# Seven buffers for kept rows, a longer first dispatch with work in it, and two score banks handed to the results

## What was changed

`kept` has seven buffers instead of six, used in turn over all batches; the first layer may run to batch FIRST[g] + 8, slot 8, instead of FIRST[g+1] + 1, slot 8, which for the first group is one batch further. After ROWS the first dispatch has 11 steps instead of 3, the later ones 1 instead of 3. Once the first layer has no more score tiles, every engine starts the turns of the result banks afresh on four banks, the two `mb` and the two halves of `sc[0]`.

```diff
+KEPT = GROUP + 1
...
-REST_B, REST_R = 1, 3
+REST_B, REST_R = 1, (11, 1, 1)
...
-                + [("ROWS", self.g)] + [None] * REST_R
+                + [("ROWS", self.g)] + [None] * REST_R[self.g]
...
-        return bool(self.slots) and (g >= len(SIZES) or self.slots[0] < (FIRST[g + 1] + 1, 8))
+        return bool(self.slots) and (g >= len(SIZES) or self.slots[0] < (FIRST[g] + KEPT + 1, 8))
...
-        self.n, self.at = 0, {}
+        self.n, self.at, self.width = 0, {}, 2
+        self.count = [0] * 4
+
+    def widen(self, step):
+
+        if step.at[0] == (BATCH, 0):
+            self.n, self.width = 0, 4
+            return True
+        return False
 
     def __call__(self, *name):
-        k, before = self.n % 2, self.n // 2
+        k = self.n % self.width
+        before = self.count[k]
+        self.count[k] += 1
         self.n += 1
         self.at[name] = k, before + 1
         return k, before
...
-        kept = sb("kept", [SEQ, GROUP, D])
+        kept = sb("kept", [SEQ, KEPT, D])
...
+        mb = [m[:, :] for m in mb] + [sc[0][:, i, :] for i in both]
...
             for step in program():
+                if turns.widen(step):
+                    pe.wait_ge(s_used[0], BATCH * SLOTS)
...
-                        g = max(g for g in range(len(SIZES)) if FIRST[g] < arg)
-                        i = arg - 1 - FIRST[g]
-                        if g and i == 0:
-                            act.wait_ge(x_scattered, 16 * TOP * FIRST[g])
-                        act.activation(kept[:, i, :], xn[0, "F"][:], ACT.Copy)
+                        b = arg - 1
+                        if b - KEPT in FIRST:
+                            act.wait_ge(x_scattered, 16 * TOP * FIRST[FIRST.index(b - KEPT) + 1])
+                        act.activation(kept[:, b % KEPT, :], xn[0, "F"][:], ACT.Copy)
...
-                                                    kept[:, b - FIRST[g], :], None).then_inc(x_scattered, 16)
+                                                    kept[:, b % KEPT, :], None).then_inc(x_scattered, 16)
```

More of the change, by code:

```diff
@@ L451, in build @@
         x_biased = [sem(f"x_biased{l}") for l in both]
-        m_filled = [sem(f"m_filled{i}") for i in both]
-        m_evacuated = [sem(f"m_evacuated{i}") for i in both]
+        m_filled = [sem(f"m_filled{i}") for i in range(4)]
+        m_evacuated = [sem(f"m_evacuated{i}") for i in range(4)]
         t_filled = [sem(f"t_filled{i}") for i in both]
@@ L569, in _ @@
             for step in program():
+                turns.widen(step)
                 for layer, stage, arg in step.todo(True) + step.todo(False):
```

## The program it belongs to

```python
def reference(x, ctx_1024, g_xattn, g_ffn, ...):
    ...
    x = x + jnp.tanh(g_xattn[0]) * _L0_xattn_ref(_layernorm(x, axis=-1), ctx_1024, ctx_1024, ...)   # softmax over 375 keys
    x = x + jnp.tanh(g_ffn[0]) * _L0_ffn_ref(_layernorm(x, axis=-1), ...)      # top 2 of 8 experts, 256 -> 1024 -> 256
    x = x + jnp.tanh(g_xattn[1]) * _L1_xattn_ref(_layernorm(x, axis=-1), ctx_1024, ...)   # top 32 of 375 scores
    x = x + jnp.tanh(g_ffn[1]) * _L1_ffn_ref(_layernorm(x, axis=-1), ...)      # top 4 of 16 experts, 256 -> 64 -> 256
    return x
```

## Where the time went without the edit

| what | value |
|---|---|
| time of the profiled execution | 1808.49 us |
| its span | 1806.8 us |
| PE busy (matmuls) | 1423.9 us (79%) |
| DVE busy | 1177.8 us (65%) |
| ACT busy | 929.3 us (51%) |
| POOL busy | 979.4 us (54%) |
| chain that ended last, shares | PE 38%, DVE 31%, POOL 11%, issue 7%, ACT 6% |
| L988, POOL, scaling of the probabilities | 354.7 us, 448 times, 813 ns of one |
| L1145, DVE, taking out the largest (from `rest`) | 352.5 us, 672 times, 531 ns of one |
| L787, PE, first expert matmul | 198.6 us, 1600 times |
| L794, PE, second expert matmul | 185.9 us, 800 times |

### Its profile

One profiled execution on the slowest core, in us unless ns is written; L12 is line 12 of the kernel. 1 busy time (PEld: TensorE's weight loads), 2 busy tenths in 40 slices (PEclk: granted clock), 3 DMA queues, 4 the chain that ended last, 5 costly groups with the idle time before them and its releaser, 6 DMA issues.

```text
span 1806.8 us, 30969 instructions
## 1 busy us (share of the span) xinstructions
PE 1423.9 (79%) x9750; PEld 1043.9 (58%) x9750; DVE 1177.8 (65%) x3585; ACT 929.3 (51%) x3110; POOL 979.4 (54%) x1432
## 2 busy tenths in 40 slices
PE   6999849997897678988888767766898886666765
PEld 3666548885554446767667544544777663444443
DVE  2334400002449975578886798999675869999993
ACT  4787625444676545455554555444445544444541
POOL 4777641225766774455554766547444546555553
PEclk8999979997999779989989888776899996767678
DMA  6000248871000323444331100004465400000000
GB/s 212 10 18 19 89 149 262 278 252 53 24 10 18 110 70 114 153 166 150 131 131 59 47 9 9 12 7 133 138 208 179 163 23 16 12 12 3 9 3 6
DMA packets 56934, 156.62 MB, mean 87 GB/s; under 512 B 14946, under 2 KB 36052, under 8 KB 43604
## 3 DMA queue, kind: packets, MB, share of 16 engines
q1 hardware_dynamic: 53700, 147.30, 24.7%
q0 software_dynamic: 3072, 7.34, 1.3%
HBM read 140.20 MB, written 14.42 MB: 86 GB/s over the span
## 4 chain that ended last, share of the span: by engine, by line
PE 38%; DVE 31%; POOL 11%; issue 7%; ACT 6%; POOLq 3%; DVEq 2%; DMA 1%; ACTq 0%
DVE rest L1145 14%; PE mb L787 10%; PE mb L794 10%; DVE tops L1153 8%; POOL etile L988 5%; PE sc L640 5%; PE tb L649 3%; ACT hT L928 2%; PE mb L701 2%; PE mb L695 2%; DVE tops L1132 2%; POOL rden L995 2%; DVE tops L1133 2%; POOLq L996 2%; PE mb L748 1%
## 5 line engine op out<-in xcount | busy, mean ns | idle before, releaser
L988 POOL TENSOR_TENSOR etile<-etile,rden 128x375 f32<-128x375 f32 x448 | 354.7, 813 | 49.2 <-issue 21.5
L1145 DVE MATCH_REPLACE8 rest<-tops,rest 128x375 f32<-128x375 f32 x672 | 352.5, 531 | 0.0
L1014 POOL TENSOR_TENSOR etile<-etile,rest 128x375 f32<-128x375 f32 x224 | 216.1, 986 | 226.9 <-DVE rest L1145 226.7
L1153 DVE MAX8 tops<-rest 128x8 f32<-128x375 f32 x672 | 332.5, 535 | 0.0
L649 PEld LDWEIGHTS tb<-ident,etile 128*125 128x125 f32 x1344 | 204.7, 213 | 149.9 <-issue 120.6
L649 PE MATMUL tb<-ident,etile 128*125 128x128 f32 x1344 | 266.4, 322 | 22.6 <-ACT pT L858 19.0
L858 ACT ACTIVATE pT<-tb 125x384 f32<-125x384 f32 x448 | 213.6, 497 | 99.4 <-PE tb L649 98.0
L1129 DVE TENSOR_REDUCE top<-sc 128x2 f32<-128x750 f32 x112 | 104.5, 934 | 190.5 <-PE sc L640 189.3
L787 PE MATMUL mb<-xT,w 128*128 128x128 f32 x1600 | 198.6, 285 | 8.0 <-ACT qt L907 6.3
L787 PEld LDWEIGHTS mb<-xT,w 128*128 128x128 f32 x1600 | 195.9, 202 | 11.9 <-ACT qt L907 7.3
L794 PE MATMUL mb<-w,hT 128*128 128x256 f32 x800 | 185.9, 386 | 16.9 <-ACT hT L928 10.2
(11 more groups left out here) (174 smaller groups left out, 2300.3 us busy)
## 6 DMA issues: line engine op xcount, KB each, us to landing
w<-in_w SPq DMA_DIRECT2D x100, 1024.0 KB, 5.0
ctxT<-in_ctxT SPq DMA_DIRECT2D x32, 375.0 KB, 3.0
b<-in_b SPq DMA_DIRECT2D x50, 128.0 KB, 4.4
xrow<-tile_rows SPq DMA_DIRECT2D x50, 128.0 KB, 4.4
tile_out<-yrow SPq DMA_DIRECT2D x50, 128.0 KB, 5.0
tile_rows<-w SPq DMA_DIRECT2D x3, 768.0 KB, 13.1
out_x<-out_row SPq DMA_DIRECT2D x16, 112.0 KB, 1.9
X<-in_x SPq DMA_DIRECT2D x1, 1680.0 KB, 10.5
```

Source lines behind the costliest of these rows:

```text
L988: pool.tensor_tensor(e[:], e[:], rden[layer][:, s:s + 1].broadcast_to([P, KEYS]), ALU.mult)\
L1014: pool.tensor_tensor(e[:], e[:], rest[(g + i) % RESTS][:], ALU.subtract)
L1145: ins = dve.match_replace(z[:], top[:, 8 * r:8 * r + 8], z[:] if r else e[:], 0.0)
L1153: linked(dve.max(tops[:, s + i, 8 * r + 8:8 * r + 16], rest[(g + i) % RESTS][:]))
```

## A guess before measuring

The prediction saw TensorE waiting for GpSimd's scattered rows in the first dispatch and VectorE nearly always busy in the last stretch. Its sum was 1810 - 20 (first dispatch) - 3 (banks) = 1787 us, range 1772 to 1800.

## Timing with the edit

The edit saved 3.5% of the run time.

The kernel takes 1745.47 us after the change (median of four runs, 1744.12 to 1747.2), against 1809.55 us before in the same comparison (1807.58 to 1810.31): a ratio of 0.9648, 95% interval 0.9631 to 0.9665, some 64 us. The forecast was 1787 us, range 1772 to 1800. It had the sign, and missed by two thirds of the gain.

The account below looks back on a forecast made before the run.

Parts of the forecast that it names:

- Sign: Whole kernel: faster by over 0.2% with chance 0.90, within 0.2% 0.04, slower 0.06.
- The first dispatch: TensorE's 23.48 us wait for scattered rows: 14 more first-layer slots fill it, saving 27 - 7, about 20 us.
- The shorter wait of the later dispatches: After the later dispatches: units move forward by two steps, worth 0 or 1 us.
- The banks: Last expert stage: four result banks may give back 3 of TensorE's 32 idle us.
- the last stretch: After the last expert stage: VectorE is busy 261.7 of 270 us, so banks bring nothing.
- The way to slower: TensorE sits before rows not yet landed, VectorE starves, interleaving costs the second layer more; about 1818 us, slower 0.06.

## Looking back

### Why the prediction was right in its sign and missed the size

**The main cause.** The gain is waiting time of VectorE in the stretch in which the second layer runs beside first-layer slots and experts. Of the 61 us between the two profiled spans 57 lie there: from the second layer's first exponential to its batch 12 the kernel took 986.5 us before and 929.3 after, with VectorE busy 781 and 778 us. Three parts each cut that idle time when made alone (the kernel before took 1803.6 us beside the banks alone and 1802.3 beside the other two): seven kept-row buffers with their new limit (1769.7 us, ratio 0.9824), one step instead of three after the second and third dispatch (1776.2 us, 0.9862), and four result banks late in the kernel (1785.7 us, 0.9895). All together gave 0.9648. What they share: VectorE waits less for the second layer's scores (that wait fell from 145.7 to 97.9 us in the stretch with all parts, and from 63.5 to 35.7 us in its later half). That the parts carry the gain is shown by the runs. The first two add up: together, on two banks, they measured 0.9696, where their product is 0.969. So the overlap is with the banks; that they serve the same waits as the other two is my reading of the stretches.

**Sign.** Forecast faster with 0.90, and it was.

**The first dispatch, forecast 20 us, was 4 to 8 us.** The forecast let 14 more first-layer slots run in TensorE's 23.5 us wait, took them to be worth 27 us later on, and charged 7: 3 or 4 because they outlast the wait, and 3 for GpSimd's scatters. The worth was right: from the first expert unit to the second layer the kernel is 26.6 us faster. The step that failed is the overlap. The first unit began 23.0 us later (270.05 against 247.07 us), not 7, and the second layer 3.6 us earlier. Most of TensorE's wait was the time of the scatters, and only three of the 14 slots stand beside them in the list of steps. There GpSimd was held 6.6 us between a reciprocal and the scaling behind it, the first layer took 4.4 us a slot, not 1.9, and the scatters took 33.2 us from first to last instead of 25.4. The other eleven slots came behind the last scatter, where only 3.8 us of the wait were left to fill, and made them 18.5. The stop of GpSimd (5.61 us ahead of 226.85) could be read in the trace of before. With the first unit eight steps sooner and all else as after, 4.7 us came here and the whole took the same 1745.8 us. Counted from the first row copy to `kept`, the second layer starts after 474.8 to 475.1 us in the three profiles with six buffers in use, and after 467.3 to 471.2 in the five with seven. Why these five differ among themselves stayed open, as three of them run the same order up to there.

**The shorter wait of the later dispatches, forecast 0 or 1 us, was 25 us alone.** The forecast took two steps to be worth their own length. With that change alone (1776.2 us, ratio 0.9862) the second layer's first five and a half batches took 441.6 instead of 469.6 us. 17 of these 28 us are at batch 5, which holds four units fewer and where the group's last unit no longer ran while the second layer stood still. 11 are in batches 1 to 3, where TensorE's idle time stayed (45 and 44 us) and its busy time fell from 219 to 209 us, with a granted clock of 1.00 (full speed) instead of 0.91 in batch 2. On top of the seventh buffer it brought as much: 0.9824 became 0.9696, both on two banks. This was the largest mis-sized term.

**The seventh buffer at the second dispatch was not in the sum at all.** The forecast read the limit for the first group only. The same line lets the first layer go to batch 14, slot 8, in the second dispatch too, so its scores end seven second-layer slots sooner. With the seventh buffer alone (1769.7 us, ratio 0.9824, of which the first dispatch is 4 to 8 us) the later part of the stretch fell from 471.0 to 441.4 us. Given the other parts, though, taking this use away cost little (1749.7 us instead of 1745.5).

**The banks, forecast 3 us, were 19 us alone and 5 on top of the rest** (two banks to the end: 1750.2 us, where after has 1745.5). The forecast looked at 32 us of idle TensorE and took a tenth. With the banks alone the same matmuls of the later part took 451.3 instead of 471.0 us. That they bring nothing in the last stretch held: from the second layer's batch 12 to the end it is 278.9 us before and 278.3 after.

**The way to slower**, TensorE standing before rows not yet landed after the shorter waits, did not come about: with these alone TensorE waits for such rows only at the first dispatch, as before. The prediction's range failed because three effects on the same mixed stretch were too small in the sum: the shorter waits at the length of their steps, the banks at a tenth of an idle time, and the second use of the seventh buffer at nothing. The first dispatch missed the other way, and its 12 to 16 us too much hid part of that.

### What to carry to other kernels

Where every engine walks one list of steps, print the list before and after a change of a limit or a delay, and look where it puts work of the engine that binds; two steps less after each of two dispatches were worth 25 us here. A gap of one engine is free room only if the work put into it needs nothing from the engine that makes the gap, and if the list puts it beside what makes the gap and not behind it: here GpSimd both scattered the rows and scaled the slots meant to fill the wait, and eleven of the 14 slots came after the last scatter. Parts that serve the same wait don't add up, so a part's worth alone (19 us) and on top of the others (5 us) are two numbers.

### What the hardware showed that was not expected

Where a `drain` on GpSimd stood right behind indirect DMAs, the engine was idle 0.80 us or more between the instructions around it (median 0.93 in 22 cases, against 0.14 in 202 others), and 6.61 us behind the very first two scatters of the kernel; 5.61 in the kernel before. The length of the drain's own record does not tell this: a record of 8.73 us in the kernel before went with 1.07 us of idle engine. And the shorter waits gave TensorE shorter busy times too: with the same 2610 matmuls in the second layer's first five and a half batches PE is busy 387.7 us before, at a granted clock of 0.89, and 370.2 us with the shorter waits alone, at 0.91. So 17.5 of the 28 us saved there are records of the same matmuls getting shorter; how much of it is clock and how much the modelled ends of matmuls that wait for others was not told apart.
